# Weight loads, filler products, paired scales and moved step pieces in a gated-attention and routed-experts kernel

## The chip, the cores and the metric

The kernel runs on one core of a Trainium2 chip. The metric is the device time of one execution in microseconds (us). The core's engines are TensorE (PE, with its weight loads as PEld), VectorE (DVE), ScalarE (ACT), GpSimd (POOL) and SyncE (SP, which here only issues transfers).

## What is computed

Four batches of 1024 tokens with 256 features pass through gated cross-attention against 77 context rows each, and then through a gated mixture of 8 experts (hidden size 1024) with two experts per token. Everything is fp32 in the reference.

```python
x = x + tanh(g_xattn) * attention(layernorm(x), layernorm(ctx) -> k, v)   # softmax over 77 rows, then Wo
xn = layernorm(x)
gates = softmax(xn @ gate_w + gate_b);  top2 = top_k(gates, 2)
x = x + tanh(g_ffn) * sum over top2 of gate * (relu(xn @ w1[e] + b1[e]) @ w2[e] + b2[e])
```

## The kernel before, in words

**Two halves.** Ahead of the expert steps come a setup and the attention of batches 0 and 1; then 71 steps follow, and the attention of batches 2 and 3 is cut into pieces that ride in the steps. Every engine has its own program, written out by hand; they meet only in semaphores.

**Setup.** SP issues x of batch 0, the context, the small vectors (semaphore `s_small`), then the attention's weights (`s_w`) and the experts' raw weights (lines 435 to 470). TensorE waits for all of `s_w` and `s_small` (1424, 1425), takes four small products (1429, 1432), transposes Wq and Wo (1437, 1441), b1 and the normalized context (1445 to 1452), makes keys and values (1456, 1457), folds the gate and the query weights (1464 to 1481), and then the first norms (1489). ScalarE copies PSUM to SBUF between these.

**Experts' weights.** Each fp32 weight is split into two fp16 halves. Per expert, ScalarE takes squares of w1 and w2 (`square`, 713), TensorE sums them over partitions (`norms`, 1489), GpSimd takes the root (`root`, 571), VectorE makes two power-of-two scales (`scales_start`, `scales`, 926 to 945), ScalarE writes the high half (`hi_part`, 721) and VectorE the low half (`lo_part`, 959). These pieces are set by hand between the tiles of batches 0 and 1. Experts 0 and 1 are loaded at once, 2 and 3 after the attention's values are folded (`s_voc`), and each later expert when a buffer's low half is done (`s_lo`, 474 to 489): expert 6 after the low half of expert 4.

**A tile** of 128 tokens of a batch (8 per batch) is transposed (1543), copied (750), scored (1557), scaled on VectorE (`score_in`, 1136), exponentiated (755), transposed (1564), multiplied with the values (1575) and added to x (`residual`, 1155). After a batch's tiles come statistics (1167), the reciprocal root on GpSimd (599), the choice of two experts, places by prefix counts (1585 to 1588), the normalized rows (`rows_norm_2`, 1174) and their fp16 high and low halves (770, 1179). GpSimd then scatters the rows to a DRAM table `xs` sorted by expert, 16 scatters per batch (`scatter_rows`, 582).

**Steps.** A step takes 128 rows of one expert from `xs`: SP loads them (504), TensorE transposes them (`turn_rows`, 1684), ScalarE copies, then `hidden` (eight chunks, 1701 to 1705), bias (852), sum (1379), high half (861), low half (1387), `output` (eight chunks, 1723 to 1725), the sum with the scaled b2 (`y_sum`, 1394), the gate (`y_scale`, 868) and an indirect add into the output on GpSimd (`scatter`, 649). In iteration s TensorE does `turn_rows(s + 2)`, `hidden(s + 1)`, the middle attention piece, `output(s)` and the last attention piece; the other engines follow the same order.

**Rounds.** The slots of the table become known batch by batch. Round 0 holds slots 0 to 8, round 1 slots 9 to 24, round 2 slots 25 to 40, round 3 slots 41 to 56. `load_rows(s)` waits until all scatters of its round's batches have landed:

```python
sp.wait_ge(s_tab, 3 * (r + 1))
sp.wait_ge(s_scat, min(r + 1, B) * KO * T * 16)
```

Rows are loaded at most four slots ahead (`U = 4`; 500 to 502). On GpSimd a step is, in order, a late power if due, `scatter(s)` (which waits for y2 of step s), the batch's row scatters of that step, an early power (`root_1`), and the copy of the row indices `index(s + 2)`.

**Registers.** The matmuls of a step address their weights by registers: TensorE's sequencer loads 16 addresses three times per step (`load_adr`, 1665, in `hidden` at chunk 5 and in `output` at chunks 2 and 7), and every fourth step the next four table indices (`load_at`, 1659, between `hidden` and `output`).

**Attention in steps.** `AT` says at which step the pieces of batches 2 and 3 begin (j = s - AT[b]); `CNT` at which step the counts are taken and the slot tables extended. At the end of batch 3 the pads of partly filled slots are placed (`pads`, 1086 to 1124): VectorE makes a mask, TensorE ranks it (1528), VectorE goes on, all in one step.

## Time and profile before

| | us |
|---|---|
| median of 3 runs (lowest, highest) | 655.29 (654.84, 656.38) |
| the profiled execution | 654.26 |
| its span from the first to the last instruction | 652.4 |
| PE busy in the span | 506.9 |
| DVE busy | 405.9 |
| ACT busy | 405.9 |
| POOL busy | 242.4 |

Rows of a timeline read: start, duration, engine, line, operation, out<-in, shape, how often, and in brackets how long the engine was idle before and what ended that. `SPq` and `PEldq` are the issuing side of a queue. A DMA row shows the issue, not the transfer. Matmul durations overlap, so the distance of starts is the cost of one in a run of many. A fp32 product is recorded as two instructions.

### The profile page before, as it was taken

Reading aid. Unit: us, or ns where it says so; the run is one execution under the profiler, and the core shown is the slowest. Engines: PE = TensorE matmul, PEld = TensorE weight load, DVE = VectorE, ACT = ScalarE, POOL = GpSimd, SP = SyncE. Lnnn points to the kernel's source line nnn. Section 1 sums busy time; section 2 is a strip of 40 time slices with the busy share of each in tenths; the row PEclk is TensorE's granted clock in tenths of the full one; section 3 lists DMA queues with packets and bytes.
Section 4 is the critical chain, followed back from the end, with each engine's and each line's share of the span. In section 5 each row is a group of like instructions: output and inputs, shape, how many; then the busy total and the mean of one; then the engine's idle time right before and its main releaser. Section 6 shows DMA issues by size and latency. Waiting matters only on the chain.

```text
span 652.4 us, 15635 instructions
## 1 busy us (share of the span) xinstructions
PE 506.9 (78%) x4705; PEld 427.8 (66%) x4706; DVE 405.9 (62%) x1218; ACT 405.9 (62%) x1061; POOL 242.4 (37%) x273
## 2 busy tenths in 40 slices
PE   0997415610578999988799988799999999999991
PEld 0566214400457888877688876588888988988891
DVE  3227896966595666887476678745555555555550
ACT  0466865545545766766566756567777777777770
POOL 3100205820118722436732332688653332323331
PEclk9996555555698999999799999999999999999997
DMA  6709721660513432433332242344333222333311
GB/s 165 259 2 324 247 72 43 207 207 6 175 17 92 97 63 35 99 99 84 93 76 35 34 109 36 81 114 78 62 60 48 46 44 51 52 51 48 46 23 19
DMA packets 47632, 57.06 MB, mean 87 GB/s; under 512 B 6855, under 2 KB 43197, under 8 KB 47423
## 3 DMA queue, kind: packets, MB, share of 16 engines
q1 hardware_dynamic: 33487, 37.52, 19.1%
q0 software_dynamic: 14064, 18.55, 16.5%
q8 instruction: 39, 0.64, 0.4%
q14 instruction: 42, 0.34, 0.2%
HBM read 33.19 MB, written 24.49 MB: 88 GB/s over the span
## 4 chain that ended last, share of the span: by engine, by line
PE 44%; DVE 9%; issue 8%; ACT 5%; DMA 2%; POOL 1%; ACTq 1%; DVEq 1%; POOLq 0%
PE hid L1701 7%; PE hid L1705 7%; PE bank L1723 7%; PE bank L1724 6%; PE bank L1725 6%; PE hid L1704 3%; PE hid L1702 3%; ACT pool L852 3%; DVE pool L1379 2%; DMA out_dram<-pool,idx 2%; PE bank L1684 2%; ACT pool L861 1%; PE bank L1557 1%; PE bank L1575 1%; DVE pool L1394 1%
## 5 line engine op out<-in xcount | busy, mean ns | idle before, releaser
L649 POOL DMA_INDIRECT out_dram<-pool,idx x71 | 113.7, 1602 | 257.1 <-ACT pool L868 222.1
L1723 PE MATMUL bank<-w2h,pool 128*128 x568 | 156.4, 275 | 13.6 <-issue 11.7
L1379 DVE TENSOR_TENSOR pool<-hid,pool 128x512 f32<-128x512 f32 x142 | 97.0, 690 | 108.6 <-ACT pool L852 108.4
L1701 PE MATMUL hid<-pool,w1h 128*128 128x256 f16 x568 | 156.0, 275 | 8.7 <-DVE pool L1379 6.1
L852 ACT ACTIVATE pool<-hid,b1s 128x128 f32<-128x128 f32 x568 | 155.7, 387 | 4.0 <-PE hid L1705 2.9
L1724 PE MATMUL bank<-w2l,pool 128*128 x568 | 156.3, 275 | 0.0
L1725 PE MATMUL bank<-w2h,pool 128*128 x568 | 156.2, 275 | 0.0
L1705 PE MATMUL hid<-pool,w1h 128*128 128x256 f16 x568 | 155.9, 274 | 0.0
L1704 PE MATMUL hid<-pool,w1l 128*128 128x128 f16 x568 | 125.1, 220 | 0.0
L1702 PE MATMUL hid<-pool,w1l 128*128 128x128 f16 x568 | 125.1, 220 | 0.0
L861 ACT ACTIVATE pool<-pool 128x512 f16<-128x512 f32 x142 | 92.0, 651 | 36.8 <-DVE pool L1379 36.7
L1387 DVE SCALAR_TENSOR_TENSOR pool<-pool 128x512 f16<-128x512 f32 x142 | 95.1, 686 | 5.4
L868 ACT ACTIVATE pool<-pool,q 128x256 f32<-128x256 f32 x71 | 36.1, 508 | 84.8 <-DVE pool L1394 82.6
L582 POOL DMA_INDIRECT xs<-xext,dest x64 | 67.2, 1049 | 20.3 <-issue 20.0
L1723 PEld LDWEIGHTS bank<-w2h,pool 128*128 128x128 f16 x568 | 56.0, 99 | 28.2 <-issue 20.6
L1701 PEld LDWEIGHTS hid<-pool,w1h 128*128 x568 | 56.0, 99 | 12.1 <-issue 11.9
L1725 PEld LDWEIGHTS bank<-w2h,pool 128*128 128x128 f16 x568 | 56.1, 99 | 7.1
L1704 PEld LDWEIGHTS hid<-pool,w1l 128*128 x568 | 55.9, 98 | 6.9
L1724 PEld LDWEIGHTS bank<-w2l,pool 128*128 128x128 f16 x568 | 56.1, 99 | 6.5
L1702 PEld LDWEIGHTS hid<-pool,w1l 128*128 x568 | 56.0, 99 | 5.9
L1705 PEld LDWEIGHTS hid<-pool,w1h 128*128 x568 | 55.9, 98 | 0.0
L641 POOL COPY idx<-pool 128x1 int32<-128x1 int32 x71 | 44.2, 623 | 10.8 <-DMA pool<-xs 10.8
(252 smaller groups left out, 711.6 us busy)
## 6 DMA issues: line engine op xcount, KB each, us to landing
pool<-in_L_ffn_w_dram SPq DMA_DIRECT2D x12, 1024.0 KB, 7.7
pool<-xs SPq DMA_DIRECT2D x71, 132.5 KB, 2.2
xb<-in_x_dram SPq DMA_DIRECT2D x4, 1024.0 KB, 5.8
out_dram<-xb SPq DMA_DIRECT2D x4, 1024.0 KB, 7.0
out_dram<-pool,idx POOLq DMA_INDIRECT x71
w1h<-in_L_ffn_w_dram SPq DMA_DIRECT2D x1, 1024.0 KB, 5.9
w1l<-in_L_ffn_w_dram SPq DMA_DIRECT2D x1, 1024.0 KB, 9.0
w2h<-in_L_ffn_w_dram SPq DMA_DIRECT2D x1, 1024.0 KB, 11.1
```

The lines of the kernel that those rows point to most:

```text
L649: g.indirect_dma_start(out=out_rows, out_offset=bass.IndirectOffsetOnAxis(ap=idx[s % U][:, 0:1], axis=0), in_=y2[s % 3], in_offset=None, c ...
L852: a.activation(hb[:, c * P:(c + 1) * P], bank[c // 2][:, (2 * (c % 2) + 1) * P:2 * (c % 2 + 1) * P], ACT.Identity, bias=b1s[:, ds(e * NH + ...
L861: a.activation(hh[s % 2][:, half], hb[:, half], ACT.Relu).then_inc(g_hh, 1)
L1379: v.tensor_tensor(part, main, part, ALU.add).then_inc(g_hb, 1)
L1387: v.scalar_tensor_tensor(hl[s % 2][:, half], hb[:, half], 0.0, hh[s % 2][:, half], ALU.max, ALU.subtract).then_inc(g_hl, 1)
L1701: t.matmul(o, wh, xhl, start=True, stop=False)
L1702: t.matmul(o[:, 0:P], wl, xh, start=False, stop=False)
L1704: t.matmul(o[:, 0:P], wl, xh, start=False, stop=False)
L1705: mm = t.matmul(o, wh, xhl, start=False, stop=True)
L1723: t.matmul(o, hh[s % 2][:, hs], wh, start=c == 0, stop=False)
L1724: t.matmul(o, hh[s % 2][:, hs], wl, start=False, stop=False)
L1725: mm = t.matmul(o, hl[s % 2][:, hs], wh, start=False, stop=c == NH - 1)
```

## The change

- ScalarE's queue issues the seven loads of the attention's weights; SP begins with the context, and x of batch 0 comes after the small vectors.
- TensorE runs 20 products of 512 columns into a free bank before it waits for the weights; the transposes of Wq and Wo come ahead of the wait for the small vectors.
- The scales are made for two experts at a time: `norms`, `root`, `scales_start` and `scales` four times instead of eight, with gg, b1 and inv scaled there instead of in `lo_part`. Squares, high and low parts sit at other tiles.
- ScalarE turns the rows of steps 0 and 1 before it makes the high halves of batch 1.
- ScalarE scales the output's sum straight from PSUM into y1, and VectorE adds b2 times the second value of q (the gate) into y2; b2 is no longer scaled as a whole.
- `load_at` loads one index per step, in `hidden` after the first chunk.
- AT and CNT move by one or two steps; GpSimd copies the indices right after the output scatter, then does the row scatters in six pieces (batches 1 and 2) or four (batch 3); `root_1` stands ahead of the output scatter, at j = 2. The pads are placed in two steps.

The diff, cut to its core:

```diff
-    AT = {2: 0, 3: 15}
-    CNT = {1: 0, 2: 13, 3: 28}
+    AT = {2: 2, 3: 17}
+    CNT = {1: 1, 2: 15, 3: 30}
...
-            sp.dma_start(xb[0][:, :, 0:D], tile_tokens(x_rows, 0)).then_inc(s_x, 16)
...
-            for dst, src in ((Wk_s, Wk), (Wv_s, Wv)):
-                sp.dma_start(dst[:, 0, :], src[0:P, :]).then_inc(s_w, 16)
-                sp.dma_start(dst[0:DC2, 1, :], src[P:DC, :]).then_inc(s_w, 16)
-            for dst, src in ((Wq_s, Wq), (Wo_s[:, :, 0:D], Wo), (gw_s[:], gate_w)):
-                sp.dma_start(dst, src.rearrange("(c p) n -> p c n", p=P)).then_inc(s_w, 16)
+            sp.dma_start(xb[0][:, :, 0:D], tile_tokens(x_rows, 0)).then_inc(s_x, 16)
...
+            def root(p):
+
+                pool.wait_ge(s_nrmc, p + 1)
+                n = nrm[:].rearrange("p e k -> p (e k)")
+                g.tensor_tensor(n, n, half[:, 0:1].to_broadcast([P, 6]), ALU.pow).then_inc(s_pow, 1)
...
             root_1(0)
             root(0)
             root(1)
+            root_2(0)
+            token_ids(0)
             root(2)
-            root_2(0)
+
+            root_1(1)
+            scatter_rows(0, 0, KO * T)
+            root_2(1)
             root(3)
-            token_ids(0)
-
-            root_1(1)
-            root(4)
-            scatter_rows(0, 0, 6)
-            root(5)
-            scatter_rows(0, 6, KO * T)
-            root_2(1)
-            root(6)
-            root(7)
             token_ids(1)
...
+            def share(b, k, n):
+                if 0 <= k < n:
+                    scatter_rows(b, KO * T * k // n, KO * T * (k + 1) // n)
+
             for s in range(S):
                 for b, j in attention_steps(s):
+                    if j == 2:
+                        root_1(b)
                     if j == 11:
                         root_2(b)
                 scatter(s)
-                if 1 <= s < 5:
-                    scatter_rows(1, 4 * (s - 1), 4 * s)
-                if AT[3] <= s < AT[3] + 4:
-                    scatter_rows(2, 4 * (s - AT[3]), 4 * (s - AT[3] + 1))
-                if AT[3] + 15 <= s < AT[3] + 19:
-                    scatter_rows(3, 4 * (s - AT[3] - 15), 4 * (s - AT[3] - 14))
+                if s + 2 < S:
+                    index(s + 2)
+                share(1, s - 1, 6)
+                share(2, s - AT[2] - 15, 6)
+                share(3, s - AT[3] - 15, 4)
                 if CNT[3] + 6 <= s < CNT[3] + 6 + E:
                     scatter_pads(2 * (s - CNT[3] - 6))
                     scatter_pads(2 * (s - CNT[3] - 6) + 1)
                 for b, j in attention_steps(s):
-                    if j == 1:
-                        root_1(b)
                     if j == 13:
                         token_ids(b)
-                if s + 2 < S:
-                    index(s + 2)
...
+            for dst, src in ((Wq_s, Wq), (Wo_s[:, :, 0:D], Wo), (gw_s[:], gate_w)):
+                act.dma_start(dst, src.rearrange("(c p) n -> p c n", p=P)).then_inc(s_w, 16)
+            for dst, src in ((Wk_s, Wk), (Wv_s, Wv)):
+                act.dma_start(dst[:, 0, :], src[0:P, :]).then_inc(s_w, 16)
+                act.dma_start(dst[0:DC2, 1, :], src[P:DC, :]).then_inc(s_w, 16)
...
+            square(1, 0)
+            square(1, 1)
             for c in range(ND):
                 act.wait_ge(s_kq, c + 1)
                 a.activation(KQ[c][:, :, 0:LC], bank[4 + c][:, 0:NC].rearrange("p (b n) -> p b n", b=B), ACT.Copy,
                              scale=ln1s[:, c:c + 1]).then_inc(s_kqc, 1)
             act.wait_ge(s_cp, 1)
             a.mul(cst[:], bank[6][:, 0:NC], SCALE).then_inc(s_cc, 1)
-            square(1, 0)
-            square(1, 1)
             hi_part(0, 0)
             hi_part(0, 1)
+            hi_part(1, 0)
+            hi_part(1, 1)
...
-                if k in (4, 5):
-                    hi_part(1, k - 4)
-                if k in (6, 7):
-                    square(2, k - 6)
+                if k in (3, 4):
+                    square(2, k - 3)
+                if k in (5, 6):
+                    square(3, k - 5)
                 if k in (8, 9):
-                    square(3, k - 8)
+                    square(4, k - 8)
             hi_part(2, 0)
             hi_part(2, 1)
             gate_exp(0)
             hi_part(3, 0)
             hi_part(3, 1)
+            square(5, 0)
+            square(5, 1)
             high_rows(0, 0, T)
-            square(4, 0)
-            square(4, 1)
+            hi_part(4, 0)
+            hi_part(4, 1)
 
...
-                    square(5, k - 1)
-                if k in (3, 4):
-                    hi_part(4, k - 3)
-                if k in (6, 7):
-                    hi_part(5, k - 6)
+                    hi_part(5, k - 1)
+                if k in (4, 5):
+                    square(6, k - 4)
                 if k in (8, 9):
-                    square(6, k - 8)
-            hi_part(6, 0)
-            hi_part(6, 1)
+                    square(7, k - 8)
             gate_exp(1)
-            square(7, 0)
-            square(7, 1)
-            hi_part(7, 0)
-            hi_part(7, 1)
-            high_rows(1, 0, T)
+            for e in (6, 7):
+                hi_part(e, 0)
+                hi_part(e, 1)
...
             def y_scale(s):
-                act.wait_ge(g_y1, s + 1)
+                act.wait_ge(g_mm2, s + 1)
                 act.wait_ge(g_q, s + 1)
-                if s >= 3:
-                    act.wait_ge(g_out, (s - 2) * 16)
-                a.activation(y2[s % 3], y1[s % 2], ACT.Copy, scale=q[s % U][:, 0:1]).then_inc(g_y2, 1)
+                if s >= 2:
+                    act.wait_ge(g_y2, s - 1)
+                a.activation(y1[s % 2], summed, ACT.Copy, scale=q[s % U][:, 0:1]).then_inc(g_y1, 1)
 
             rows_T(0)
             rows_T(1)
+            high_rows(1, 0, T)
...
+                dve.wait_ge(s_scl, p + 1)
+                v.tensor_tensor(gg[:, e], scl[:, e, 0], scl[:, e, 1], ALU.mult).then_inc(s_gg, 1)
+                b1_e = b1s[:, 2 * p * NH:2 * (p + 1) * NH].rearrange("p (e c) -> p e c", e=2)
+                v.tensor_tensor(b1_e, b1_e, scl[:, e, 0:1].to_broadcast([P, 2, NH]), ALU.mult).then_inc(s_b1e, 1)
+                dve.wait_ge(s_gg, p + 1)
+                v.reciprocal(inv[:].rearrange("p (e k) -> p e k", k=2)[:, e, 0], gg[:, e]).then_inc(s_inve, 1)
...
+            lo_part(0, 0)
+            lo_part(0, 1)
...
-                if k == 1:
+                if k in (1, 3):
+                    lo_part(1, k // 2)
+                if k == 9:
                     scales_start(1)
-                if k in (2, 4):
-                    lo_part(0, k // 2 - 1)
-                if k == 3:
+                if k == 10:
                     scales(1)
-                if k in (6, 8):
-                    lo_part(1, k // 2 - 3)
-                if k == 9:
-                    scales_start(2)
-                if k == 10:
-                    scales(2)
             mean_2(0)
-            scales_start(3)
+            lo_part(2, 0)
             choose_1(0)
-            scales(3)
             choose_2(0)
-            lo_part(2, 0)
+            lo_part(2, 1)
             gates(0)
             places(0)
             rows_norm_2(0, 0, T)
-            lo_part(2, 1)
             lo_part(3, 0)
-            lo_part(3, 1)
+            scales_start(2)
             low_rows(0, 0, T)
+            scales(2)
             stats_1(1, 0, T)
             mean_1(1)
+            lo_part(3, 1)
 
             for k in range(T + 5):
                 tile_of(1, k)
-                if k == 1:
-                    scales_start(4)
-                if k == 2:
-                    scales(4)
-                if k == 4:
-                    scales_start(5)
-                    lo_part(4, 0)
-                if k == 5:
-                    scales(5)
-                    lo_part(4, 1)
+                if k in (1, 2):
+                    lo_part(4, k - 1)
+                if k in (4, 5):
+                    lo_part(5, k - 4)
                 if k == 7:
                     counts(0)
-                if k in (8, 9):
-                    lo_part(5, k - 8)
                 if k == 10:
                     tables(0)
             mean_2(1)
-            scales_start(6)
+            scales_start(3)
             choose_1(1)
-            scales(6)
+            scales(3)
             choose_2(1)
-            scales_start(7)
-            scales(7)
             lo_part(6, 0)
             gates(1)
...
+                if s == CNT[3] + 5:
+                    pads_place()
...
-                v.tensor_tensor(q[s % U][:], xg[s % U][:, ds(e + GC, 1)], inv[:, ds(e, 1)], ALU.mult).then_inc(g_q, 1)
+                v.tensor_tensor(q[s % U][:], xg[s % U][:, ds(e + GC, 1)].to_broadcast([P, 2]), inv[:, ds(2 * e, 2)], ALU.mult).then_inc(g_q, 1)
...
-                if s >= 2:
-                    dve.wait_ge(g_y2, s - 1)
-                dve.wait_ge(g_mm2, s + 1)
-                v.tensor_tensor(y1[s % 2], summed, b2s[:, ds(e * D, D)], ALU.add).then_inc(g_y1, 1)
+                dve.wait_ge(g_y1, s + 1)
+                if s >= 3:
+                    dve.wait_ge(g_out, (s - 2) * 16)
+                v.scalar_tensor_tensor(y2[s % 3], b2s[:, ds(e * D, D)], q[s % U][:, 1:2], y1[s % 2], ALU.mult,
+                                       ALU.add).then_inc(g_y2, 1)
...
-            v.tensor_tensor(b2s.rearrange("p (e d) -> p e d", e=E), b2s.rearrange("p (e d) -> p e d", e=E),
-                            gg[:].rearrange("p (e a) -> p e a", a=1).to_broadcast([P, E, D]), ALU.mult).then_inc(s_b2g, 1)
-            dve.wait_ge(s_b2g, 1)
...
+            pe.wait_ge(s_const, 5)
+            for _ in range(20):
+                t.matmul(bank[3], ones16[:], ones16[:].rearrange("p (a n) -> p a n", a=1).to_broadcast([P, 4, P]),
+                         start=True, stop=True)
...
+            pe.wait_ge(s_small, 16 * 10)
...
+            def norms(p):
+
+                pe.wait_ge(s_ssq, 2 * p + 2)
+                t.matmul(bank[7][:, 0:6], ones[:], ssq[:, 2 * p:2 * p + 2, :].rearrange("p e k -> p (e k)"), start=True,
+                         stop=True).then_inc(s_nrm, 1)
...
                 tile_of(0, k)
-                if k == 0:
+                if k == 8:
                     norms(1)
-                if k == 8:
-                    norms(2)
-            norms(3)
             position(0)
+            pe.wait_ge(s_ohp, 2)
+            norms(2)
 
             for k in range(T + 3):
                 tile_of(1, k)
-                if k == 0:
-                    pe.wait_ge(s_ohp, 2)
-                    norms(4)
-                if k == 3:
-                    norms(5)
                 if k == 6:
-                    pe.wait_ge(s_nrmc, 6)
                     count(0)
                 if k == 8:
                     turn_table(0)
             pe.wait_ge(s_tab, 1)
-            norms(6)
-            norms(7)
+            norms(3)
...
-                if s == CNT[3] + 4:
+                if s == CNT[3] + 5:
                     rank_pads()
...
+                    if c == 1 and 1 <= s < S - 1:
+                        load_at(s + 1)
...
-                if s % U == 2 and s + 3 < S:
-                    load_at(s + 3, min(U, S - s - 3))
```

## Rows read from the trace of the kernel before

**Rows 1.** The page: the chain that ended last, by engine.
```profile
PE 44%; DVE 9%; issue 8%; ACT 5%; DMA 2%; POOL 1%; ACTq 1%; DVEq 1%; POOLq 0%
```

**Rows 2.** Windows: length, busy time (PE, PEld, DVE, ACT, POOL), clock, DMA share, GB/s.
```profile
17.00:41.00 24.00, 23.52 (x67) 14.93 (x68) 4.37 (x25) 9.15 (x25) 1.67 (x1) 1.00 0.49 172
315.00:320.00 5.00, 4.81 (x23) 3.48 (x24) 2.94 (x6) 4.10 (x14) 4.08 (x4) 0.50 0.55 108
500.00:550.00 50.00, 47.81 (x516) 42.68 (x514) 27.47 (x53) 37.55 (x108) 15.81 (x18) 1.00 0.28 46
```

**Rows 3.** Line L1394: all 71, first and last start; one in the timeline.
```profile
L1394 DVE TENSOR_TENSOR pool<-bank,pool x71: 410/418/426, 185.0 to 640.4; 128x256 f32<-128x256 f32 x71
...
201.62 0.42 DVE L1394 TENSOR_TENSOR pool<-bank,pool 128x256 f32<-128x256 f32 x1 [1.48 <-PE bank L1725]
```

**Rows 4.** Timeline of the setup, 13 to 52 us.
```profile
13.13 0.20 ACT L683 ACTIVATE tg<-gates_in 128x2 f32<-128x2 f32 x1 [11.05 <-DMA boc<-in_L_xattn_bo_dram]
...
17.05 1.84 PE L1429 MATMUL bank<-ln1c,w1h 128*128 128x1 f32 x8 [17.05 <-DMA gw_s<-in_L_ffn_gate_w_dram]
...
23.49 1.40 PE L1456 MATMUL hid<-w2l,w1l 128*128 128x308 f32 x2 [0.42 <-ACT w2l L694]
...
36.66 4.09 PE L1475 MATMUL bank<-w2l,w2h 128*128 128x308 f32 x8
...
41.62 0.28 PE L1489 MATMUL bank<-ssq,ones 128*128 128x3 f32 x2
...
43.37 1.94 PE L1504 MATMUL hid<-w1h,w1l 128*77 128x264 f32 x8
...
48.02 1.99 ACT L721 ACTIVATE w2h<-pool,scl 128x2048 f16<-128x2048 f32 x1
...
51.37 0.30 DVE L1136 SCALAR_TENSOR_TENSOR xf<-hid,rs,cst 128x77 f32<-128x77 f32 x1 [2.79 <-PE hid L1557]
```

**Rows 5.** Timeline from batch 1 to the first step, 120 to 180 us.
```profile
120.68 0.38 SPq L459 DMA_DIRECT2D pool<-in_L_ffn_w_dram  x1
...
131.30 1.91 ACT L713 ACTIVATE w1l<-pool 128x2048 f16<-128x2048 f32 x1 [2.42 <-DMA pool<-in_L_ffn_w_dram]
...
136.89 0.18 DVE L1167 BATCH_NORM_AGGREGATE mv<-st 128x2 f32<-128x6 f32 x1
...
151.75 0.16 DVE L926 COPY nrm<-bank 128x3 f32<-128x3 f32 x1 [7.75 <-PE bank L1489]
...
163.06 2.35 DVE L959 SCALAR_TENSOR_TENSOR w2l<-pool,scl,w2h 128x2048 f16<-128x2048 f32 x1
...
165.32 2.67 DVE L1174 TENSOR_SCALAR xf<-xb,mv,rs 128x256 f32<-128x256 f32 x8
...
177.73 2.28 DVE L1403 TENSOR_TENSOR pool<-pool,gg 128x2048 f32<-128x2048 f32 x1
```

**Rows 6.** Register loads by line (ns least/median/most), and the gap behind one.
```profile
L1659 PEldq TENSOR_LOAD <-at_tab x19: 495/1193/1344, 152.3 to 615.6; - x19
...
L1665 PEldq TENSOR_LOAD <-VO x213: 1100/1107/3009, 154.0 to 634.3; - x107
...
347.58 0.27 PE L1723 MATMUL bank<-w2h,pool 128*128 x1 [0.61 <-issue]
```

**Rows 7.** Output scatters, batch 1's last row scatter, row load, all row loads.
```profile
L649 POOL DMA_INDIRECT out_dram<-pool,idx x71: 1541/1567/2420, 186.7 to 643.3; - x71
...
224.25 0.96 POOL L582 DMA_INDIRECT xs<-xext,dest  x1 [0.30 <-issue]
...
227.60 2.82 SPq L504 DMA_DIRECT2D pool<-xs  x3
...
pool<-xs SPq DMA_DIRECT2D x71, 132.5 KB, 2.2
```

**Rows 8.** Timeline: waits of VectorE in step 18, TensorE at the pads.
```profile
314.01 0.30 DVE L1136 SCALAR_TENSOR_TENSOR xf<-bank,rs,cst 128x77 f32<-128x77 f32 x1 [5.55 <-issue]
...
422.73 0.19 PE L1528 MATMUL bank<-pad_c,before 128*128 128x16 f16 x1 [3.26 <-DVE pad_c L1110]
```

140 lines of the change are left out of this document (64 added, 76 removed).

## The prediction

> **What bounds the kernel now.** I read the chain of waits first, then busy time by windows, then the timeline of the stretch before the expert steps, then the steps. The chain is 44% TensorE, 9% VectorE, 8% "issue" and 5% ScalarE [rows 1]: TensorE owns the steps and no engine owns what comes ahead of them. In the steps TensorE is busy 47.81 of 50 us at a granted clock of 1.00 [rows 2]. The first output of a step (L1394) is at 185.0 us and the last at 640.4 [rows 3], 70 intervals of 6.5 us. So 185 us pass before the steps pay anything; that is a chain of small waits between engines, and most of the change is aimed at it. The rest touches the steps, where anything that TensorE waits for counts in full.
>
> **The change, part by part.** The sums are made against the profiled execution, 654.26 us (span 652.4), which lies 1.0 under the median of the runs, 655.29.
>
> *Setup.* TensorE starts at 17.05, when the last weight (gw_s) has landed, though ScalarE had its small vectors at 13.13 [rows 4]. With the weights on ScalarE's queue from the start, they land by an estimated 8 to 9 us, and the small columns, without the load of x ahead of them, between 10.5 and 12.4; I take 11.3. From then to the keys' product (L1456, 6.4 us after the first product today) 4.7 us are left, since the eight transposes run earlier: 16 instead of 23.5. The normalized context is not late: its chain moves up by the issue of x and its megabyte. The same 18.1 us lead to norms (L1489): 34.1. Expert 1's squares fall in ScalarE's wait for L1475. From the norms today 8.4 us pass to the end of the second hi part (41.62 to 50.0: two squares of 1.9, two hi parts of 2.0); after the change 2.5 for the scales and four hi parts of 2.0 (44.5), while VectorE, after its own folds, has two lo parts of 2.3 left and ends at 46.3. The first score (L1136) goes from 51.4 to 46.4 [rows 4]: **-5.0**. Bounds: -3 (columns as late as today) and -9.5 (below, the warm clock).
>
> *The fillers.* Twenty products of 512 columns lie in a wait and cost nothing; cover gone, they would cost at most 8.5 us (20 of 512 columns at 1.2 GHz, an estimate). What they buy is the question. The granted clock reads 1.00 from 17 to 41 us [rows 2], but L1475 took 4.09 us for 8 records of 308 columns there and L1504 1.94 us for 8 of 264 later [rows 4]: 1.66 against 0.92 ns a column, so these were 1.2 and 2.4 GHz. TensorE had been busy 23.52 of those 24 us with the setup's fp32 products, and still ran slowly. Fillers that end at 8 to 10 us, followed by a wait for the columns, should leave the projections slow: 0. The Trainium skill (TensorE: Matmul & The Clock Gate, Part 1: The HAM clock gate) says that the halved clock is the default and sustained activity releases it; by that rule alone the projections could run at full rate, which is the third rival.
>
> *The two batches.* From the first score to the statistics after batch 1 today is 51.4 to 136.9 [rows 4, 5]. Batch 0's loop is bound by ScalarE with the same work (-0.5). Between the batches lo parts now fill the waits for GpSimd's powers (-2.5). Batch 1's loop loses two rounds of scales and their small folds (-3.7). But the load of expert 6 starts with the lo part at tile step 2 and its square sits at step 4: today the load is issued at 120.68 and ScalarE still waits 2.42 us for it at 131.30 [rows 5], 10.6 us, with nearly three tile steps in between. Now about 3.5 us lie between, so ScalarE waits 7, of which VectorE covers some 1.5 (+5.6). Together **-1.1**; from -7 if the load is quick to +2.
>
> *Between batch 1 and the steps.* Today VectorE waits 7.75 us for the last expert's norms (L926 at 151.75), and rows are normalized (L1174) from 165.3 to 168.0 [rows 5]. With all squares done inside the loop the chain is VectorE's own work: statistics 0.9, power 1.7, choice 3.5, one pair of scales 1.6, half a wait, four lo parts of 2.35 [rows 5], gates and places 2.0, rows 2.7: 22.2 instead of 31.1, **-8.9**.
>
> *First step.* From 168.0 to 185.0 today. Scaling b2 (L1403, 2.28 us [rows 5]) goes. ScalarE turns the rows before it makes the high halves, so the first hidden product runs while VectorE is still busy. The rest is high rows 2.1, bias 2.4, sum and split 2.3, low rows 2.3, the next pair 2.7 and the output 0.5: 12.3, **-4.7**. The first output comes 19.7 us earlier.
>
> *Register loads.* Every fourth step TensorE's sequencer loads four indices (L1659, median 1.19 us) between two address loads of 1.11 us (L1665, 213 of them), and the array runs dry: 0.61 us before L1723 at 347.58 [rows 6]. 17 such steps, 0.61 to 0.75: 10 to 13, taken as 11. One index instead: 0.50 us, the least of L1659. Its new place, after the first of eight chunks, has over 0.9 us of products ahead and 1.3 behind it before the next address load; loads of 1.11 us some 1.6 us apart leave no gap today, so I take 0: **-11**. At the other end it shows 0.61 in every step (second rival).
>
> *Scatters in six pieces.* This one costs. Slots 0 to 8 are round 0; row 9 belongs to round 1, and its load waits until all 16 scatters of batch 1 have landed. TensorE turns row 9 ahead of the hidden product of step 8, right after the output of step 6. Today the last four scatters sit in step 4: the last at 224.25, row 9 loaded at 227.60 [rows 7], in time. Now the last three sit in step 6, *behind* its output scatter, which waits for y2. From the output's end: 1.9 to that scatter's issue (1.7 between the firsts of L1394 and L649 [rows 3, 7]); 1.6 for it and 0.3 of issue, less the part that the next covers; 3.8 for three scatters of 0.96 and 0.30; 0.6 for the index that is now ahead of them, an estimate midway between those two; 2.4 until the load is issued; 2.2 to land [rows 7]: 12.1 with 0.7 covered, less 1.3 of attention products. TensorE stands 10.8 us, and SP's later loads and GpSimd's next output scatter are queued behind it. After today's stall in step 18 the granted clock was 0.50 from 315 to 320 us, with TensorE busy 4.81 of 5 [rows 2], worth up to 2.4; of that I take 1.7: 12.5. Batch 2 has the same (row 25, pieces in steps 17 to 22): **+25**; 20 to 30.
>
> *Other pieces in the steps.* In step 18 VectorE waits 5.55 us at 314.01 [rows 8] for a power that stands behind four scatters on GpSimd; with three per step and the power ahead of the output scatter some 1.2 is left: -4.5. Statistics, counts and tables no longer meet in steps 0 and 1, whose two intervals took 16.6 (185.0 to 201.62 [rows 3]) against 13.0 at the mean: -3.5. The pads are split, so TensorE's wait of 3.26 us (L1528 [rows 8]) goes: -3.3. Two plain steps move to the front: +0.5. ScalarE reads the sum and VectorE adds b2 after it: TensorE's bank is free as soon, VectorE's later half falls in its wait for the attention product; 0, at most 0.1 a step. The wider q, the index ahead of the pieces and one more memset lie on idle engines: 0; without that cover 0.1 a step.
>
> Sum: -5.0 - 1.1 - 8.9 - 4.7 - 11 + 25 - 4.5 - 3.5 - 3.3 + 0.5 = -16.5. 654.26 - 16.5 = 637.8; on the runs' scale, plus 1.0, **638**.
>
> **The rivals.**
> 1. *The pieces land in time.* If TensorE has other work or GpSimd is not held by y2, the +25 falls away: 613. For it: today's rows came in time although GpSimd ran late. Against it: the program order on GpSimd, and 12 us from output to row. Chance 0.12.
> 2. *Slower: the load of an index in each step drains TensorE's queue.* At 0.61 us in 70 steps it adds 43 instead of taking 11: 638 + 54 = 692. It decides from 0.24 us a step (16.5 over 70). For it: 0.61 at the present place. Against it: a shorter load, farther from the others. Chance 0.06.
> 3. *The fillers keep the clock up.* The projections then take half of their 18 us, but ScalarE's squares wait for expert 1's load and the scales follow those; worked through, 4.6 earlier: 633. Against it are the busy 24 us of rows 2. Chance 0.16. The Trainium skill's rule (same title and section) is on its side; the trace agrees that the rate doubles, not yet that these fillers do it.
> 4. The stalls are longer than reckoned, or batch 0 waits for its loads: 645 to 660. Chance 0.06.
>
> **How the numbers follow.** The forecast has 0.60, with an own range of 628 to 648: about 5 each way from the setup and the batches and 5 from the two stalls. With rival 3 inside it that is 0.76; the range reaches down to rival 1, 611 to 650. A measurement can tell about 0.2% from no change. Slower is rival 2 and the far end of 4, 0.08; within 0.2% 0.02; faster 0.90.
>
> **What would show it.** Right: L1136 first at 45 to 48 us; the wait of 7.75 us gone; L1394 first near 165; no idle before L1723 by "issue"; two holes of 10 us or more in TensorE before L1684, each ended by a load from xs, with a halved clock behind it; ScalarE waiting some 7 us for expert 6. Wrong: steps all longer than today (2), no holes (1), L1475 at half its time (3), or a first output that is not 15 us earlier.

## The result and the profile after

The changed kernel takes **644.73 us** (median of 8 runs, 643.14 to 646.10) against 656.06 us for the kernel before (8 runs, 654.84 to 656.39): a ratio of 0.9827, interval 0.9813 to 0.9841, or 11.3 us less. The forecast was 638 with a range of 611 to 650; its terms add up to -16.5, which taken from 655.29 gives 638.8. The profiled execution took 645.56 us (span 643.8), 8.7 under the one of before; the sums below go by these two executions, which lie near the top of the runs after and under the lowest of the runs before, so that they show a smaller gain than the medians.

First the page of the kernel after: the chain by engine, and the row that answers to L1723 of before.

```profile
PE 31%; DVE 4%; issue 3%; DMA 3%; POOL 2%; ACT 1%; ACTq 0%; DVEq 0%; SPq 0%; POOLq 0%
...
L1709 PE MATMUL bank<-w2h,pool 128*128 x568 | 155.5, 274 | 1.8 <-issue 1.3
```

"Issue" is down from 8% [rows 1] to 3%, and the output's products hardly wait for the sequencer any more (1.3 us in all). Next the lines that answer to [rows 3, 6]: ScalarE's read of the output's sum, which is now the first use of it, and the load of one index.

```profile
L861 ACT ACTIVATE pool<-bank,q x71: 457/474/479, 165.8 to 631.4; 128x256 f32<-128x256 f32 x71
...
L1644 PEldq TENSOR_LOAD <-at_tab x71: 317/488/802, 141.5 to 616.9; - x71
```

The first sum is read at 165.8 instead of 185.0, and the last at 631.4 instead of 640.4. So 19.2 us are gained ahead of the steps, and the 70 intervals between the two take 465.6 instead of 455.4: **10.2 of them are given back in the steps**. The windows show where (length, busy time of PE, PEld, DVE, ACT and POOL with counts, granted clock, DMA share, GB/s):

```profile
17.00:41.00 24.00, 23.23 (x63) 13.49 (x63) 5.27 (x32) 12.81 (x29) 3.00 (x2) 0.59 0.44 155
200.00:220.00 20.00, 9.27 (x84) 7.71 (x84) 6.67 (x21) 5.92 (x18) 9.88 (x10) 0.77 0.31 74
...
218.00:221.00 3.00, 2.85 (x20) 2.42 (x21) 0.16 (x1) 1.21 (x3) 0.00 (x0) 0.50 0.44 107
346.00:351.00 5.00, 4.75 (x32) 3.94 (x33) 0.85 (x2) 2.01 (x6) 0.00 (x0) 0.51 0.33 85
...
500.00:550.00 50.00, 50.00 (x547) 45.64 (x545) 30.39 (x55) 41.85 (x109) 15.89 (x18) 1.00 0.31 50
```

In plain steps TensorE is now busy all 50 us, where it was 47.81 [rows 2]. But from 200 to 220 us it is busy 9.27 of 20. That is a hole, and it comes twice. The timeline of GpSimd, SyncE, TensorE and VectorE around the first:

```profile
206.94 0.48 DVE L1386 SCALAR_TENSOR_TENSOR pool<-pool,q 128x256 f32<-128x256 f32 x1 [0.19 <-ACT pool L861]
...
208.18 1.59 POOL L640 DMA_INDIRECT out_dram<-pool,idx  x1 [1.20 <-issue]
209.17 0.80 POOL L632 COPY idx<-pool 128x1 int32<-128x1 int32 x1
210.14 0.98 POOL L578 DMA_INDIRECT xs<-xext,dest  x1 [0.17 <-issue]
211.42 0.97 POOL L578 DMA_INDIRECT xs<-xext,dest  x1 [0.30 <-issue]
212.69 0.96 POOL L578 DMA_INDIRECT xs<-xext,dest  x1 [0.30 <-issue]
...
215.98 4.07 SPq L498 DMA_DIRECT2D pool<-xs  x4
...
218.15 0.61 PE L1668 MATMUL bank<-ident,pool 128*128 128x128 f16 x4 [10.65 <-DMA pool<-xs]
...
226.28 0.48 DVE L1386 SCALAR_TENSOR_TENSOR pool<-pool,q 128x256 f32<-128x256 f32 x1 [0.75 <-ACT pool L861]
```

Read it from the end. TensorE stood 10.65 us for row 9. SP issued that load at 215.98, once the last row scatter of batch 1 (issued at 212.69) had landed. Those scatters stand on GpSimd behind the output scatter of step 6 (208.18), which needs y2 of 206.94. The second hole, of 10.66 us, ends at 346.25 at the same line. Each makes one interval of about 20 us where its neighbours take 7.1, and behind each the granted clock is at 0.50 for some microseconds while TensorE is at work again (218 to 221 and 346 to 351 us). A third hole of the same kind, which the prediction did not count, is small: TensorE waits 1.07 us for row 41, the first that needs batch 3 (timeline).

```profile
456.88 0.40 PE L1668 MATMUL bank<-ident,pool 128*128 128x128 f16 x4 [1.07 <-DMA pool<-xs]
```

The setup, which was to gain 5.0, gained 1.4:

```profile
1.95 6.56 PE L1415 MATMUL hid<-ones 128*128 128x512 f16 x20 [1.95 <-POOL macc L530]
10.80 0.63 PE L1422 MATMUL bank<-ident,w1h 128*128 128x128 f32 x4 [2.28 <-DMA w1l<-in_L_xattn_Wv_dram]
...
12.92 1.82 PE L1432 MATMUL bank<-ln1c,w1h 128*128 128x1 f32 x8 [1.06 <-DMA boc<-in_L_xattn_bo_dram]
...
16.93 0.36 PE L1439 MATMUL bank<-ident,w1h 64*128 64x64 f32 x1 [1.33 <-DMA w1h<-in_L_ffn_b_dram]
...
18.94 1.40 PE L1450 MATMUL hid<-w2l,w1l 128*128 128x308 f32 x2 [0.42 <-ACT w2l L695]
...
37.66 0.28 PE L1481 MATMUL bank<-ssq,ones 128*128 128x6 f32 x2
...
49.99 0.29 DVE L1142 SCALAR_TENSOR_TENSOR xf<-hid,rs,cst 128x77 f32<-128x77 f32 x1
```

The small columns land at 12.9, and then b1 is missing until 16.93: its load stands on SP's queue behind the megabyte of x. The keys' product (L1450) starts at 18.94, where I had 16. From batch 1 to the steps (timeline):

```profile
107.34 0.37 SPq L453 DMA_DIRECT2D pool<-in_L_ffn_w_dram  x1
...
116.76 1.91 ACT L708 ACTIVATE w1l<-pool 128x2048 f16<-128x2048 f32 x1 [6.40 <-DMA pool<-in_L_ffn_w_dram]
...
133.69 0.18 DVE L1173 BATCH_NORM_AGGREGATE mv<-st 128x2 f32<-128x6 f32 x1
...
152.88 2.67 DVE L1180 TENSOR_SCALAR xf<-xb,mv,rs 128x256 f32<-128x256 f32 x8
```

ScalarE stands 6.40 us for expert 6. From the statistics to the last normalized row 21.9 us pass instead of 31.1 [rows 5]. Last, three waits in the attention steps (timeline):

```profile
283.15 0.48 DVE L1386 SCALAR_TENSOR_TENSOR pool<-pool,q 128x256 f32<-128x256 f32 x1 [0.75 <-ACT pool L861]
...
288.33 0.38 PE L1515 MATMUL bank<-ident,slot_row 128*1 128x128 f32 x2 [1.90 <-DVE slot_row L1042]
...
313.49 0.30 DVE L1142 SCALAR_TENSOR_TENSOR xf<-bank,rs,cst 128x77 f32<-128x77 f32 x1 [2.75 <-POOL rs L591]
```

VectorE now waits for ScalarE before it can finish an output, with the counts of the batch queued behind; and it still waits 2.75 us for the power of batch 3, which stood behind three row scatters.

### The profile page after: what moved, and what is told of

Its sections match the earlier page's. It is cut to its first block and busy times, and to the rows that moved or that the text cites. A ratio compares the mean times of both kernels' runs of the same rounds, so it can differ in the third digit from the quotient of the medians.

```text
span 643.8 us, 15633 instructions
## 1 busy us (share of the span) xinstructions
PE 514.8 (80%) x4717; PEld 433.1 (67%) x4718; DVE 407.3 (63%) x1173; ACT 418.2 (65%) x1061; POOL 248.3 (39%) x270
## 3 DMA queue, kind: packets, MB, share of 16 engines
q1 hardware_dynamic: 32223, 36.60, 18.7%
## 5 line engine op out<-in xcount | busy, mean ns | idle before, releaser
L640 POOL DMA_INDIRECT out_dram<-pool,idx x71 | 115.2, 1623 | 263.0 <-DVE pool L1386 201.2
L845 ACT ACTIVATE pool<-hid,b1s 128x128 f32<-128x128 f32 x568 | 168.9, 373 | 13.3 <-PE hid L1691 6.8
L1687 PE MATMUL hid<-pool,w1h 128*128 128x256 f16 x568 | 158.5, 279 | 11.0 <-DVE pool L1371 5.1
L1691 PE MATMUL hid<-pool,w1h 128*128 128x256 f16 x568 | 158.3, 279 | 0.0
L1688 PE MATMUL hid<-pool,w1l 128*128 128x128 f16 x568 | 126.8, 223 | 0.0
L1690 PE MATMUL hid<-pool,w1l 128*128 128x128 f16 x568 | 126.8, 223 | 0.0
L854 ACT ACTIVATE pool<-pool 128x512 f16<-128x512 f32 x142 | 89.8, 636 | 44.6 <-DVE pool L1371 44.4
L578 POOL DMA_INDIRECT xs<-xext,dest x64 | 69.8, 1091 | 17.2 <-issue 16.5
L1687 PEld LDWEIGHTS hid<-pool,w1h 128*128 x568 | 56.8, 100 | 19.4 <-issue 17.3
L1690 PEld LDWEIGHTS hid<-pool,w1l 128*128 x568 | 56.8, 100 | 7.9
L632 POOL COPY idx<-pool 128x1 int32<-128x1 int32 x71 | 56.4, 795 | 13.9 <-DMA pool<-xs 13.9
L1688 PEld LDWEIGHTS hid<-pool,w1l 128*128 x568 | 56.8, 100 | 5.9
L835 ACT COPY pool<-bank 128x512 f16<-128x512 f16 x71 | 40.8, 575 | 25.8 <-PE bank L1668 25.8
L1691 PEld LDWEIGHTS hid<-pool,w1h 128*128 x568 | 56.8, 100 | 0.0
## 6 DMA issues: line engine op xcount, KB each, us to landing
w2h<-in_L_ffn_w_dram SPq DMA_DIRECT2D x1, 1024.0 KB, 11.1
```

The costliest lines, as they stand in the source:

```text
L640: g.indirect_dma_start(out=out_rows, out_offset=bass.IndirectOffsetOnAxis(ap=idx[s % U][:, 0:1], axis=0), in_=y2[s % 3], in_offset=None, c ...
L845: a.activation(hb[:, c * P:(c + 1) * P], bank[c // 2][:, (2 * (c % 2) + 1) * P:2 * (c % 2 + 1) * P], ACT.Identity, bias=b1s[:, ds(e * NH + ...
L854: a.activation(hh[s % 2][:, half], hb[:, half], ACT.Relu).then_inc(g_hh, 1)
L1687: t.matmul(o, wh, xhl, start=True, stop=False)
L1688: t.matmul(o[:, 0:P], wl, xh, start=False, stop=False)
L1690: t.matmul(o[:, 0:P], wl, xh, start=False, stop=False)
```

## The experiments

Twelve kernels. Unless said otherwise each is the changed kernel with one edit, so 644.73 is what to compare with; ratios are against the kernel before, run on the same chip. Its medians there and with the changed kernel lie between 655.28 and 656.06, so differences under 1 us say nothing. An interval is the distance from one start of L1386 (L1394 before) to the next; "step 7" stands for the interval that ends at the output of step 7.

**1. Four pieces again**

```diff
-                share(1, s - 1, 6)
-                share(2, s - AT[2] - 15, 6)
+                share(1, s - 1, 4)
+                share(2, s - AT[2] - 15, 4)
```

> The changed kernel with the row scatters of batches 1 and 2 in four pieces again (four per step, steps 1 to 4 and 17 to 20). Theory (the last three scatters sit behind the output scatter of the step that TensorE must finish before it needs the next round's row): both holes of TensorE before L1668 (10.65 us at step 7 and about as much at step 23) go, two step intervals fall from 19.4 and 20.2 to about 7, so -25 from 644.7: about 620. Rival A (the row's load is late for another reason, such as the queue of SP or the number of scatters on GpSimd): the holes stay near 10 us and the time within 3 of 644.7. Rival B (four scatters per step delay the power of batch 3 again): VectorE's wait in step 20 grows from 2.75 to about 5, which gives back 2 to 3 of the 25: 622.

Measured: 626.50 (ratio 0.9554, 0.9540 to 0.9569), 18.2 less and not 25. Both holes are gone (intervals of 7.4 and 7.0). But step 5 takes 12.6 instead of 8.4 and step 20 takes 14.2 instead of 10.8: 7.6 us. The timeline of step 5 shows why:

```profile
193.55 1.68 POOL L591 TENSOR_TENSOR rs<-vv,neghalf 128x8 f32<-128x8 f32 x1
...
195.34 0.30 DVE L1142 SCALAR_TENSOR_TENSOR xf<-bank,rs,cst 128x77 f32<-128x77 f32 x1 [4.65 <-POOL rs L591]
```

Rival B was right in kind. It counted on 2 to 3 us in step 20, which gave back 3.4, and left out step 5, which gave back 4.2: the power of the next batch stands behind four scatters, in both batches.

**2. Six pieces, ahead of the output scatter**

```diff
-                scatter(s)
-                if s + 2 < S:
-                    index(s + 2)
                 share(1, s - 1, 6)
                 share(2, s - AT[2] - 15, 6)
                 share(3, s - AT[3] - 15, 4)
+                scatter(s)
+                if s + 2 < S:
+                    index(s + 2)
```

> The changed kernel with six pieces as it has them, but issued ahead of the step's output scatter instead of behind it. If the program order on GpSimd (behind the wait for y2) makes the stall, the last three scatters of batch 1 start about 7 us earlier, right behind the index copy of the step before (202.8 us), and end near 207; the load is issued near 209.5 and row 9 is there near 211.7, 4.2 us after TensorE is ready for it at 207.5 (it was 218.15): each of the two holes falls from 10.7 to about 4, the halved clock behind it stays away or is shorter, and the time is -13 to -17: 628 to 632. If the number of pieces alone makes it, the holes stay near 10 and the time near 645.

Measured: 627.30 (0.9563, 0.9549 to 0.9578), 17.4 less. The load of row 9 is issued at 206.69, and the hole is half as long (timeline):

```profile
210.27 0.61 PE L1668 MATMUL bank<-ident,pool 128*128 128x128 f16 x4 [5.47 <-DMA pool<-xs]
```

The second hole is 4.08 us, so 9.55 are left of 21.3. With the number of pieces unchanged, their place alone took half of the stall away: steps 7 and 23 together fall by 12.2, so the program order on GpSimd makes about half of it. What is left goes with fewer pieces (experiments 1 and 8). The rest of the gain is not the holes: steps 5, 20 and 39 take 6.7, 6.9 and 5.5 instead of 8.4, 10.8 and 7.1, the first two without the wait for the power and the last without the wait for row 41 (the edit moves batch 3's pieces too). The expectation had the time nearly right but counted on smaller holes and left these three steps out.

**3. Four indices every fourth step**

```diff
-                    if c == 1 and 1 <= s < S - 1:
-                        load_at(s + 1)
...
+                if s % U == 2 and s + 3 < S:
+                    load_at(s + 3, min(U, S - s - 3))
                 attention_mid(s)
```

> The changed kernel with four table indices loaded every fourth step between hidden and output, as before, instead of one per step. Theory (as predicted): 17 gaps of 0.61 to 0.75 come back, +11: 655 to 656. Rival (what the per-step load saves in plain steps is lost in the steps that attention lengthens): plain steps go from 5.50 to 5.74 on average, 30 of them +7, and the attention steps do not change: 651 to 652.

Measured: 656.91 (1.0015, 1.0006 to 1.0025), 12.2 more: the whole gain of the change is gone. The waits by line show the gaps back ahead of the output's products (engine, line, what it waited for: us, times, longest), 15.3 against 1.3:

```profile
PE bank L1708 <- issue: 15.3, 25, 0.9
```

The predicted 11 holds, and the rival's 6 to 7 falls.

**4. b1 loaded ahead of x**

```diff
+            sp.dma_start(b1row, b1.rearrange("e (c p) -> (e c) p", p=P)).then_inc(s_b1, 16)
             sp.dma_start(xb[0][:, :, 0:D], tile_tokens(x_rows, 0)).then_inc(s_x, 16)
-            sp.dma_start(b1row, b1.rearrange("e (c p) -> (e c) p", p=P)).then_inc(s_b1, 16)
```

> The changed kernel with the load of b1 issued ahead of x of batch 0 instead of behind it. Theory (the projections start late, at 18.94 instead of 16, because TensorE's transpose L1439 waits until 16.93 for b1, which stands behind a megabyte of x on SP's queue): L1439 starts at 15.6, right behind L1435; L1450 at 17.6, the first score (L1142) at 48.7 instead of 50.0, the time -1.3: 643.4. Rival (the normalized context or the copies are as late): L1450 moves by less than 0.4 us and the time by nothing.

Measured: 641.12 (0.9768, 0.9749 to 0.9786). The interval lies under that of the changed kernel, but the runs spread from 639.73 to 644.67. In the profiled one (644.67) TensorE's timeline shows the wait gone:

```profile
15.30 0.37 PE L1439 MATMUL bank<-ident,w1h 64*128 64x64 f32 x1
...
17.30 1.39 PE L1450 MATMUL hid<-w2l,w1l 128*128 128x308 f32 x2 [0.42 <-ACT w2l L695]
...
47.70 1.15 PE L1550 MATMUL hid<-KQ,xT 128*128 128x85 f32 x4 [3.27 <-ACT xT L747]
```

The keys' product starts 1.64 earlier. In the traces of the changed kernel and of experiments 1, 2, 3, 6, 7, 8 and 10, whose setups are the same up to there, it starts at 18.57 to 18.94, so that b1 held up the keys is shown. That it held up the first score is not: its product comes 1.05 earlier than in the changed kernel (48.75 to 47.70), but in those eight traces it comes anywhere from 47.40 to 49.20. They differ in when the clock rises behind the projections: from 34 to 38 us the mean granted clock is 0.93 in experiment 7, 0.64 in the changed kernel and 0.50 in experiment 10. And in this execution nothing of the 1.05 reaches the steps, since ScalarE stands longer for expert 6 (7.31 us instead of 6.40) and the first sum is read at 165.8, as in the changed kernel (ScalarE's timeline):

```profile
116.64 1.91 ACT L708 ACTIVATE w1l<-pool 128x2048 f16<-128x2048 f32 x1 [7.31 <-DMA pool<-in_L_ffn_w_dram]
```

What the edit is worth at the end, 0.9 by the profiled executions or 3.6 by the medians, stays open.

**5. No fillers**

```diff
-            for _ in range(20):
-                t.matmul(bank[3], ones16[:], ...)
```

> The changed kernel without its 20 filler products. Theory (the fillers raise the clock by 6.2 us, but TensorE then waits 2.3 us and 1.1 us and the granted clock is back at 0.50 from 13 us on, before the projections start): the eight products from 18.94 keep their 1.39 us, the first score stays within 0.5 us of 49.99 and the time within 1 of 644.7. Rival (they do speed up what follows): the projections or the last setup products take longer than with them, and the time is +2 or more.

Measured: 645.32 (0.9846, 0.9827 to 0.9864): no difference that the intervals can tell. The twenty fillers buy nothing that can be measured. The two rows of TensorE's timeline without them:

```profile
10.61 1.09 PE L1419 MATMUL bank<-ident,w1h 128*128 128x128 f32 x4 [10.61 <-DMA w1l<-in_L_xattn_Wv_dram]
...
18.65 1.40 PE L1447 MATMUL hid<-w2l,w1l 128*128 128x308 f32 x2 [0.42 <-ACT w2l L695]
```

The first transposes take 1.09 instead of 0.63, inside a wait; the projections take the same 1.40.

**6. VectorE's addition of b2 behind the end-of-step work**

```diff
-                y_sum(s, e[s])
                 attention_end(s)
+                y_sum(s, e[s])
```

> The changed kernel with VectorE's addition of b2 (L1386) put behind the end-of-step attention work (statistics, counts, row normalization) instead of ahead of it; nothing else. Theory (the addition now waits for ScalarE's scaling, 0.75 us and 0.47 more than the sum it replaced, and holds up the counts behind it, so that TensorE waits 1.90 us for L1042 in step 16, where it did not before): that wait falls below 1 us, steps 14 to 16 and 29 to 31 shorten by 1 to 1.5 each batch, in all -2 to -4: 641 to 643. Rival (the counts are as late for another reason): within 1 of 644.7, and outputs that come later make the two holes longer: up to +5.

Measured: 648.16 (0.9878, 0.9859 to 0.9896), 3.4 more. TensorE's wait for L1042 falls from 1.90 to 0.24 in step 16, as the theory said. But the outputs now come late for GpSimd, and the powers behind them: steps 5 and 20 take 12.4 and 11.6, and step 39, where TensorE waits 4.37 us for row 41, takes 11.8 instead of 7.1. The waits by line, where VectorE's wait for the power was 6.4 in the changed kernel:

```profile
DVE xf L1142 <- POOL rs L591: 11.2, 3, 5.2
```

Moving the addition trades one wait for a longer one.

**7. Expert 6's squares two tile steps later**

```diff
-                if k in (4, 5):
-                    square(6, k - 4)
+                if k in (6, 7):
+                    square(6, k - 6)
```

> The changed kernel with the squares of expert 6 two tile steps later in batch 1 (at 6 and 7 instead of 4 and 5). Theory (ScalarE stands 6.40 us at 116.76 for expert 6's load, with the tiles of batch 1 behind it): the wait falls under 2 us, the statistics after batch 1 (L1173, 133.69) come 3 to 5 us earlier, the time is -3 to -5: 640 to 641.5. Rival (the wait moves to the load of expert 7, or the norms and the choice behind batch 1 were the bound): the wait shows at square 7 and the time stays within 1.

Measured: 641.84 (0.9794, 0.9768 to 0.9821), 2.9 less, with an interval that overlaps that of the changed kernel a little (from 0.9813). The wait for expert 6 is gone, and one of 2.48 for expert 7 stands in its place (ScalarE's timeline), as the rival had it in part. The first finished output comes at 162.6 instead of 166.5, but 1.4 of these 3.9 were there at the first score (48.64 instead of 49.99), ahead of the edit. From the first score to the first output 114.0 us pass instead of 116.5: the edit is worth 2.5.

```profile
125.08 1.91 ACT L708 ACTIVATE w1l<-pool 128x2048 f16<-128x2048 f32 x1 [2.48 <-DMA pool<-in_L_ffn_w_dram]
```

**8. Five pieces, ahead of the output scatter**: experiment 2 with 5 for 6.

> The changed kernel with the row scatters of batches 1 and 2 in five pieces, each ahead of its step's output scatter, and the power of batch 3 (and 2) ahead of both. With six pieces ahead the holes were 9.5 us together, with four behind there were none but the power behind four scatters cost 4.1 in step 5 and 3.4 in step 20. Theory: the last piece is issued 7 us earlier than with six, no hole is left before L1668, steps 5 and 20 take about 7: 627.3 - 13 = 614 (612 to 617). Rival (three or four scatters per step ahead of the output scatter push the power of step 5 or 20 or the output back): 620 or more.

Measured: 618.22 (0.9423, 0.9406 to 0.9439), 26.5 less than the changed kernel and 1.2 over the expected range. Steps 5 and 20 take 6.7 and 7.4, steps 7 and 23 still 8.7 and 10.8, where none of the holes was to be left. The waits by line:

```profile
PE bank L1668 <- DMA pool<-xs: 12.8, 3, 9.8
```

9.8 of it is the wait for the first row of all, ahead of the steps; 3.0 is left of the holes.

**9. More fillers, with b1 ahead of x**

```diff
-            for _ in range(20):
+            fill(28)
...
+            fill(4)
             pe.wait_ge(s_small, 16 * 10)
```

> The changed kernel with b1's load ahead of x (as in the run before, 641.1 median, first score product L1550 at 47.70) and, added to it, 28 fillers instead of 20 and 4 more behind the transposes of Wq and Wo, so that TensorE hardly stops between 2 us and the projections. Theory A (the clock stays up when the holes of 2.5 and 0.8 us are filled): the granted clock reads 1.00 from 8 to 30 us, the eight projections (1.39 us each at 17.3) take half, ScalarE's squares become the bound, and L1550 starts 3 to 5 us earlier: 636 to 638. Theory B (the setup's fp32 products do not keep the clock up whatever came before): the clock falls again by 20 us, L1550 moves by less than 1 us, the time is within 2 of 641.

Measured: 639.85 (0.9767, 0.9730 to 0.9803); against experiment 4 that is 1.3 on the medians, and the intervals overlap. Windows of the setup, then TensorE's timeline:

```profile
12.00:16.00 4.00, 3.25 (x26) 2.65 (x25) 2.29 (x7) 2.67 (x15) 0.00 (x0) 1.00 1.01 364
16.00:20.00 4.00, 4.00 (x8) 1.43 (x6) 3.52 (x18) 0.52 (x1) 0.24 (x1) 0.56 1.04 379
20.00:24.00 4.00, 4.00 (x7) 1.50 (x6) 0.00 (x0) 2.78 (x4) 1.43 (x1) 0.50 1.05 388
```

```profile
12.63 0.95 PE L1437 MATMUL bank<-ln1c,w1h 128*128 128x1 f32 x8
...
15.66 0.79 PE L1455 MATMUL hid<-w2l,w1l 128*128 128x308 f32 x2 [0.75 <-ACT w2l L695]
...
17.63 1.39 PE L1455 MATMUL hid<-w2l,w1l 128*128 128x308 f32 x2
...
45.09 1.15 PE L1555 MATMUL hid<-KQ,xT 128*128 128x85 f32 x4 [3.28 <-ACT xT L747]
```

Neither theory holds whole. The clock is kept: the small products of L1437 take 0.95 instead of 1.86 (experiment 4), the first projection takes 0.79 instead of 1.39, and the first score's product comes at 45.09, 2.6 earlier than in experiment 4 and outside the 47.40 to 49.20 of the unchanged setups. Then the clock falls, between 16 and 17 us by the mean of 0.56, and the rest of the projections runs at half rate. TensorE is busy without a gap from 15.66 us on; ahead of that stands a wait of 0.75 us. Whether that wait or the projections let the clock fall is not shown.

**10. The output's sum as before**: VectorE adds the scaled b2, then ScalarE scales.

```diff
+            v.tensor_tensor(b2s..., b2s..., gg..., ALU.mult).then_inc(s_b2g, 1)
...
-                v.scalar_tensor_tensor(y2[s % 3], b2s[:, ds(e * D, D)], q[s % U][:, 1:2], y1[s % 2], ALU.mult,
-                                       ALU.add).then_inc(g_y2, 1)
+                v.tensor_tensor(y1[s % 2], summed, b2s[:, ds(e * D, D)], ALU.add).then_inc(g_y1, 1)
...
-            a.activation(y1[s % 2], summed, ACT.Copy, scale=q[s % U][:, 0:1]).then_inc(g_y1, 1)
+            a.activation(y2[s % 3], y1[s % 2], ACT.Copy, scale=q[s % U][:, 0:1]).then_inc(g_y2, 1)
```

> The changed kernel with the output's sum as it was before: b2 scaled once by gg on VectorE, VectorE adds it to the sum from PSUM, ScalarE scales that into y2. Theory (VectorE's wait of 0.75 us for ScalarE ahead of L1386 counts in the steps that VectorE bounds): steps 14 to 16 together fall from 25.2 to about 23 and steps 29 to 31 from 25.2 to about 23, while the first output comes 2.3 later for the scaling of b2: about -2, 642 to 643.5. Rival (the order of the two engines costs nothing): the six steps stay at 25.2 each three and the time is +1.5 to +2.5.

Measured: 648.44 (0.9892, 0.9872 to 0.9912), 3.7 more. Steps 14 to 16 fall from 25.2 to 23.1, as the theory said; steps 29 to 31 only to 24.2, step 39 takes 9.3 instead of 7.1, where TensorE waits 3.01 us for row 41, and the first sum is read at 169.4, 3.6 later (0.4 of it at the first score already) and not 2.3. The new order costs where VectorE is the bound, 3.1 us in these six steps; what it saves at the start and in step 39 is more, so it is worth its place.

**11. The kernel before, with the row scatters of batch 1 in six pieces**

```diff
-                if 1 <= s < 5:
-                    scatter_rows(1, 4 * (s - 1), 4 * s)
+                if 1 <= s < 7:
+                    scatter_rows(1, KO * T * (s - 1) // 6, KO * T * s // 6)
```

> The kernel before with one part of the change: the row scatters of batch 1 in six pieces in steps 1 to 6 instead of four in steps 1 to 4 (behind the output scatter, as there). Theory: one hole of 9 to 12 us in TensorE ahead of turn_rows(9), and nothing of it for the other batches; with a halved clock behind it +10 to +13: 666 to 669. Rival (the longer steps of the kernel before, or fewer scatters in steps 1 to 4, absorb it): +3 or less.

Measured: 665.35 (1.0151, 1.0130 to 1.0172), 10.1 more. Step 7 takes 19.7, and TensorE's timeline has the hole:

```profile
242.53 0.61 PE L1684 MATMUL bank<-ident,pool 128*128 128x128 f16 x4 [10.98 <-DMA pool<-xs]
```

One part alone, put into the old kernel, makes the loss of one hole (step 7 took 7.2 there).

**12. Four repairs together**: the edits of experiments 4, 7 and 9, and five pieces ahead with more of them at the start.

```diff
+                cut = (0, 4, 8, 11, 14, 16) if n == 5 else [KO * T * i // n for i in range(n + 1)]
...
+                share(1, s - 1, 5)
+                share(2, s - AT[2] - 15, 5)
+                share(3, s - AT[3] - 15, 4)
                 scatter(s)
...
                     square(6, k - 6)
```

> The changed kernel with four repairs together: the row scatters of batches 1 and 2 in five pieces ahead of the output scatter, now 4, 4, 3, 3 and 2 of them (with 3, 3, 3, 3 and 4 steps 7 and 23 still took 8.8 and 10.8); b1's load ahead of x with the 12 added fillers (-4.9 by its run); expert 6's squares two tile steps later (-2.9 by its run). If these add up: 618.2 - 4.9 - 2.9 - 3 to 5 for what is left of the two holes: 606 to 608, with steps 7 and 23 under 8. If the first outputs that come earlier meet rows that come no earlier, the holes stay: 610 to 612.

Measured: **610.59** (0.9312, 0.9296 to 0.9328), under both kernels, and 2.6 over the range for gains that add up. It lies in the other range, 610 to 612, but not for the reason given there, for the holes did not stay. The waits by line:

```profile
PE bank L1674 <- DMA pool<-xs: 10.2, 2, 9.9
...
DVE xf L1143 <- POOL rs L591: 4.9, 3, 2.2
```

The holes are gone (10.2 less the 9.9 ahead of the steps; steps 7 and 23 take 7.8 and 7.0). But with four scatters at the start of each batch the power is late again: steps 5 and 20 take 7.4 and 8.6 instead of 6.7 and 7.4. The first finished output comes at 160.2, 5.3 earlier than in experiment 8, and not by the 7.8 that the two single gains promised. 2.9 of it are there at the first score (46.10 instead of 48.95), and 2.4 come between that and the first output, as much as in experiment 7. So what experiment 7 gained between the two marks carries over; the 7.8 is a sum of differences of medians, in which the spread of the setup counts as well.

## Why the prediction was right, and where it was wrong

By the profiled executions, in the order of its parts:

| term | predicted | measured |
|---|---|---|
| setup to the first score | -5.0 | -1.4 |
| the two batches | -1.1 | -1.8 |
| statistics to normalized rows | -8.9 | -9.2 |
| first step | -4.7 | -6.8 |
| register loads | -11 | -12.2 (experiment 3) |
| two holes | +25 | +25.3 (19.3 and 20.1, less 7.1 each) |
| VectorE's wait in step 18, now 20 | -4.5 | -2.2 (13.0 to 10.8); see below |
| counts and statistics spread | -3.5 | -3.5 (24.3 to 20.8 over three intervals) |
| the order of scale and sum | 0 | +4.6 (two groups of three intervals, 22.9 to 25.2) |
| pads | -3.3 | -3.3 |
| the wait for row 41 (step 39) | 0 | +1.5 (5.6 to 7.1) |
| two plain steps to the front | +0.5 | +1.4 (12.5, where two plain steps take 11.1) |

The first four are distances between starts and add up to the 19.2. That this is so near the 19.7 of the prediction is luck: the setup fell 3.6 short, and the first step gained 2.1 more than reckoned, for a reason that no run shows. The paired scales, the turned rows and the split pads were not tested one by one; their rows are readings of the two traces. The others are taken from intervals that also hold some of the register gaps, so that they need not add up to 10.2 exactly.

**The stall was found and sized right.** Its place, its cause and its length are shown from four sides: the timeline of the changed kernel, four pieces instead of six (no holes), the same pieces put ahead (21.3 us of holes down to 9.55) and the same pieces in the old kernel (10.1 more for one hole). The halved clock behind it is there too: 12.2 and 13.0 are lost at holes of 10.65 and 10.66, the rest of it with the granted clock at 0.50. That row 41 would see the same in small was missed.

**The setup failed at one step**: "the small columns ... between 10.5 and 12.4; I take 11.3", and that the transposes then lead straight to the keys. The columns came at 12.9, and behind them TensorE waited for b1, which the change leaves behind x on SP's queue. I moved x past the columns and did not look at what else stands behind x. Of the 2.9 us by which the keys came late, 1.6 are the columns and 1.3 the wait for b1. The products that follow took 18.7 us (18.94 to 37.66) instead of 18.1, which adds the rest of the 3.6. The -1.4 itself is one execution: over the eight traces with this setup the first score starts at 48.64 to 50.44, -0.9 to -2.7, and never near the -5.0.

**"TensorE's bank is free as soon, VectorE's later half falls in its wait for the attention product; 0"** failed in the six steps where the choice, the counts and the row normalization keep VectorE busy without a wait. There the 0.75 us in which it stands for ScalarE counts. Experiment 10 gives the steps 14 to 16 back 2.1 and the steps 29 to 31 back 1.0, of 2.3 each; what makes the rest is not shown.

**Step 18**: "some 1.2 is left" was 2.75. Three scatters stand ahead of the power, and experiment 1 shows the price of four. Of the 10.8 us of step 20 a part is a halved clock, though: from 316 to 321 us the granted clock is 0.66 in the mean. In experiments 4, 5, 7 and 9, whose edits do not touch this step, it reads 1.00 there, VectorE waits 2.08 to 2.75 and step 20 takes 8.4 to 9.1. Against the 13.0 of before that is -3.9 to -4.6, so the term was nearer than its row in the table.

**The sum.** 637.8 plus 1.0 is 638.8; the 638 of the forecast lost the fraction.

**The rivals.** That the pieces land in time fell, and so did the drained queue: the output's products idle 1.3 us by "issue" over all steps, against 11.7. The longer stalls of the fourth rival did not come either. That the fillers keep the clock up for the projections fell for these twenty (experiment 5). The Trainium skill (TensorE: Matmul & The Clock Gate, Part 1: The HAM clock gate) has the halved clock as the default, which activity releases. The fillers agree with that: the last ten, from 6.2 us on, start 0.21 us apart, half of the 0.43 before. The projections agree less: in experiment 9 they began at the full clock and lost it, and then TensorE was busy 4.00 of 4.00 us from 20 to 24 us and the granted clock stayed at 0.50; in the changed kernel it was busy 23.23 of 24 us from 17 to 41 us at a mean of 0.59. My reason for taking 0, that a wait after the fillers lets the clock fall, is at best half of it.

## What to carry to other kernels

Before a batch of transfers is spread over more steps, look for the instruction that each piece will be queued behind, and count from that one's release, not from the step's number; the same pieces one place earlier cost 17 us less, 12 of them in the holes. When a gain is read from one trace, compare the stretch that the edit touches and not the total: here the start of the steps moved by more than a microsecond between executions of the same setup. When a load is moved past a large one, list all that still stands behind the large one. An extra hop between engines is free only in the steps where the engine that waits has time to wait: look at the steps in which it has none.

## What the runs showed of the hardware that I had not expected

The granted clock read 1.00 in the setup of the kernel before, though its fp32 products took 1.40 us [rows 2, 4]; with fillers ahead, the same products took 1.39 at a reading of 0.50. Without fillers (experiment 5) the column reads 1.00 up to 48 us and the first transposes take 1.09 instead of 0.63. So until its first change in a trace the column says nothing here, and the duration of a known product does. And a clock at its upper level fell in experiment 9 between 16 and 17 us, shortly after a wait of 0.75 us, and stayed at 0.50 from 20 to 24 us while fp32 products followed one another without a gap.
